# Dynamic time warping and a quantised MLP on one core: meeting rows gathered by TensorE, the chain of the meeting rearranged, marks of the path's first cell in three operations

### What does this kernel compute?

```python
def align_one(small, large):              # small 64 x 256, large 512 x 256
    D = sqrt(max(|a|^2 + |b|^2 - 2 a b, 0))            # 64 x 512
    R[i, j] = D[i, j] + min(R[i-1, j], R[i, j-1], R[i-1, j-1])
    # from (63, 511) back to (0, 0): the least of diagonal, up, left
    expanded[j] += small[i]  for every cell (i, j) of the path
x = x + align_one(ctx_1024, layernorm(x))              # x 8 x 512 x 256
q = layernorm(x)                    # quantised to 8 bits, as are w1, w2, b1, b2
h = relu(quant(q @ w1.T + b1))                          # 1024 wide
x = x + h @ w2.T + b2
```

### What does the change do?

Seven of the eight meeting rows are no longer summed on VectorE: TensorE multiplies each row of `R` by an identity whose lanes are masked (`lane_of_row`, made by ScalarE) and accumulates the seven in a bank, and VectorE adds the eighth to it. The slots of the forward sweep compute a diagonal in the place of a meeting row. Of `NL_more`, ScalarE makes six of nine rows. Three diagonals less stand in the chain of the meeting and none in the way back. `NL_start` is made in parts: two rows ahead of the scans, four rows in slot 38 and three in slot 37, between the entering marks and the scan; before, it was one row and then eight.

```diff
--- before.py
+++ after.py
@@ -43,6 +43,8 @@
 OT = D // P
 ACT_ONE, W_ONE = 16.0, 64.0
 WARM = (14, 5, 2)
+EARLY_MORE = SLOTS - 3
+MARKS_AT = {SLOTS - 2: (3, CH - 1), SLOTS - 3: (0, 3)}
 
 QMAX, QMIN = 127.0, -128.0
 
@@ -131,6 +133,7 @@
         flags_rev = XT[:, :, :, :, :].rearrange("p a u k d -> p (a u k d)").bitcast(bf16)[:, 0:SLOTS * W].rearrange(
             "p (s w) -> p s w", w=W)
         meet = sb("meet", [P, W + 1])
+        lane_of_row = sb("lane_of_row", [P, CH - 1, P])
         meet_min = sb("meet_min", [P, W])
         meet_over = sb("meet_over", [P, W])
         meet_cost = sb("meet_cost", [P, W])
@@ -205,6 +208,7 @@
         def early_sum(g, j, h):
             return (bank23, bank67)[j][h][:, 0, :] if g == 0 else early_bank[h][:, D * j:D * j + D]
 
+        met_rows = bank01[1][:, 0:W + 1]
         turn_banks = [bank01[0], bank01[1], flat4.bitcast(f32), bank5]
 
 
@@ -250,6 +254,9 @@
         back_done = sem("back_done")
         cells_done = sem("cells_done")
         own_marked = sem("own_marked")
+        lanes_marked = sem("lanes_marked")
+        rows_met = sem("rows_met")
+        more_made = sem("more_made")
         x1_ready = sem("x1_ready")
         sums_read = sem("sums_read")
         sums_copied = [sem(f"sums_copied{g}") for g in range(2)]
@@ -310,8 +317,16 @@
             dst = PB[at:at + HR, 2 * k:2 * k + 2, :, :].rearrange("i g t w -> i (g t) w")[:, h:8:2, W * cc:W * cc + W]
             queue.dma_start(dst, src).then_inc(path_in[k], 16)
 
+        def scan_count(row):
+
+            return 5 * row - 6
+
+        def flags_count(s):
+
+            return scan_count(s + 3) + 1
+
         def back_count(lo):
-            return 3 + 4 * (SLOTS - lo)
+            return 4 + 4 * (SLOTS - lo)
 
         def load_x(queue, k, a):
             queue.dma_start(X[:, tile_of(k, B // 2 * a):tile_of(k, B // 2 * a) + B // 2, :],
@@ -565,6 +580,9 @@
             for k in range(CH + 1):
                 nc.scalar.activation(order_own[:, k, :], order_back[:, :], ACT.Copy,
                                      scale=own_slot[:, k:k + 1]).then_inc(own_marked, 1)
+            for c in range(CH - 1):
+                nc.scalar.activation(lane_of_row[:, c, :], ident[:, :], ACT.Copy,
+                                     scale=last_row[:, c:c + 1]).then_inc(lanes_marked, 1)
 
 
             act.wait_ge(w_loaded, 64)
@@ -652,6 +670,10 @@
                     act.wait_ge(hq_ready, clips_of(g - 2))
                 nc.scalar.activation(h_int[:, g % 2, n, :], hidden_banks[i % 3][:, :], ACT.Identity, bias=b1_s[:, n:n + 1],
                                      scale=1.0 / W_ONE).then_inc(h_rounded, 1)
+
+            act.wait_ge(step_done, flags_count(EARLY_MORE - 1))
+            nc.scalar.activation(NL_more[:, 0:EARLY_MORE - HR + 1, :], NL[:, HR - 1:EARLY_MORE, :], ACT.Identity,
+                                 bias=shifts[:, 6:7]).then_inc(more_made, 1)
 
             for p in range(INNER):
                 lo, hi = PIECE_AT[p], PIECE_AT[p - 1] if p else SLOTS
@@ -847,11 +869,9 @@
                 steps[0] += 1
                 ins.then_inc(step_done, 1)
 
-            def meeting_row(c):
-                if c == 0:
-                    return nc.vector.tensor_scalar(meet[:, :], R[:, HR, :], last_row[:, 0:1], None, ALU.mult)
-                return nc.vector.scalar_tensor_tensor(out=meet[:, :], in0=R[:, HR + c, :], scalar=last_row[:, c:c + 1],
-                                                      in1=meet[:, :], op0=ALU.mult, op1=ALU.add)
+            def last_meeting_row():
+                return nc.vector.scalar_tensor_tensor(out=meet[:, :], in0=R[:, SLOTS - 1, :], scalar=last_row[:, CH - 1:CH],
+                                                      in1=met_rows, op0=ALU.mult, op1=ALU.add)
 
             def forward(lo, hi):
                 for s in range(lo, hi):
@@ -861,9 +881,7 @@
                         signal(nc.vector.stream_shuffle(carry[:, s:s + 1], R[:, s, W:W + 1], right))
                     signal(nc.vector.tensor_tensor(M[:, s, 1:W + 1], R[:, s, 1:W + 1], R[:, s, 0:W], ALU.min))
                     ready = steps[0]
-                    if s >= HR:
-                        signal(meeting_row(s - HR))
-                    elif s >= 2:
+                    if s >= 2:
                         signal(diagonal(s - 2))
                     v.wait_ge(step_done, ready)
                     if s == 0:
@@ -921,7 +939,8 @@
                 v.wait_ge(dve_order, own[0] - behind)
 
             v.wait_ge(step_done, scan_at[SLOTS - 2])
-            chained(meeting_row(CH - 1))
+            v.wait_ge(rows_met, 1)
+            chained(last_meeting_row())
             signal(nc.vector.tensor_tensor(M[:, SLOTS - 1, 1:W + 1], R[:, SLOTS - 1, 1:W + 1], R[:, SLOTS - 1, 0:W], ALU.min))
             chain_wait()
             chained(nc.vector.tensor_tensor(meet_min[:, :], meet[:, 1:W + 1], meet[:, 0:W], ALU.min))
@@ -932,11 +951,11 @@
             flags_at = steps[0]
             chain_wait()
             chained(nc.vector.tensor_tensor(meet_cost[:, :], meet[:, 1:W + 1], meet_over[:, W - 1::-1], ALU.add))
-            signal(diagonal(HR - 2))
+            signal(diagonal(SLOTS - 3))
             chain_wait()
             chained(nc.vector.tensor_reduce(best[:, :], meet_cost[:, :], mybir.AxisListType.X, ALU.min))
             v.wait_ge(step_done, flags_at)
-            signal(nc.vector.tensor_scalar(NL_more[:, :, :], NL[:, HR - 1:SLOTS, :], 1.0, None, ALU.add))
+            signal(nc.vector.tensor_scalar(NL_more[:, EARLY_MORE - HR + 1:, :], NL[:, EARLY_MORE:SLOTS, :], 1.0, None, ALU.add))
             chain_wait()
             chained(nc.vector.scalar_tensor_tensor(out=meet_at[:, :], in0=meet_cost[:, :], scalar=best[:, :], in1=order[:, 0, :],
                                                    op0=ALU.is_equal, op1=ALU.mult))
@@ -945,34 +964,28 @@
             chained(nc.vector.reduce_max(best_at[:, :], meet_at[:, :], mybir.AxisListType.X))
             chain_wait(1)
             chained(nc.vector.transpose(bests_T[:, 0, :], bests[:, 0, :]))
-            signal(diagonal(SLOTS - 1))
-            diagonals_at = {SLOTS - 1: steps[0]}
             chain_wait(1)
             chained(nc.vector.transpose(bests_T[:, 1, :], best_at[:, :].to_broadcast([P, TW])))
             chain_wait(1)
             chained(nc.vector.tensor_reduce(least[:, :], bests_T[:, 0, :], mybir.AxisListType.X, ALU.min))
-            signal(diagonal(HR - 1))
+            signal(diagonal(SLOTS - 1))
             chain_wait()
             chained(nc.vector.scalar_tensor_tensor(out=chosen[:, :], in0=bests_T[:, 0, :], scalar=least[:, :],
                                                    in1=bests_T[:, 1, :], op0=ALU.is_equal, op1=ALU.mult))
-            signal(diagonal(HR + 6))
-            diagonals_at[HR + 6] = steps[0]
+            signal(diagonal(SLOTS - 2))
             chain_wait()
             chained(nc.vector.reduce_max(start[:, :], chosen[:, :], mybir.AxisListType.X))
-            signal(diagonal(HR + 5))
-            diagonals_at[HR + 5] = steps[0]
+            v.wait_ge(more_made, 1)
             chain_wait()
 
             def start_at(lo, hi):
                 return nc.vector.scalar_tensor_tensor(out=NL_start[:, lo:hi, :], in0=order_own[:, lo:hi, :], scalar=start[:, :],
                                                       in1=NL_more[:, lo:hi, :], op0=ALU.not_equal, op1=ALU.mult)
 
-            v.wait_ge(step_done, diagonals_at[SLOTS - 1])
+            v.wait_ge(step_done, steps[0])
 
 
             def steps_of(s):
-                if s in diagonals_at and s < SLOTS - 1:
-                    v.wait_ge(step_done, diagonals_at[s])
                 return nc.vector.scalar_tensor_tensor(out=code[:, s, :], in0=A[:, s, :], scalar=1.0,
                                                       in1=NL[:, s, 1:W + 1], op0=ALU.add, op1=ALU.mult)
 
@@ -1078,7 +1091,7 @@
                     op0=ALU.mult, op1=ALU.add).then_inc(res_ready, t1 - t0)
 
             v.wait_ge(own_marked, CH + 1)
-            start_at(CH, CH + 1).then_inc(back_done, 1)
+            start_at(CH - 1, CH + 1).then_inc(back_done, 1)
             steps_of(SLOTS - 1).then_inc(back_done, 1)
             n = 2
             scan_n = 0
@@ -1093,11 +1106,12 @@
                     if s + 1 in PIECE_AT[INNER:]:
                         p = PIECE_AT.index(s + 1)
                         on_path(s + 1, PIECE_AT[p - 1])
-                    if HR <= s - 2:
-                        signal(diagonal(s - 2))
-                        diagonals_at[s - 2] = steps[0]
-
-                v.wait_ge(back_done, n)
+
+                entered = n
+                if s in MARKS_AT:
+                    start_at(*MARKS_AT[s]).then_inc(back_done, 1)
+                    n += 1
+                v.wait_ge(back_done, entered)
                 if s >= HR - 1:
                     nc.vector.tensor_tensor_scan(Y[:, s, :], NL_start[:, s - HR + 1, :], enter[:, s % 2, :],
```

(8 more changed lines are left out.)

### What does the profiler show before the change?

How to read it: one execution, slowest core, us unless ns; L and a number is a source line. 1 busy time by engine, 2 the same in 40 slices (tenths; PEclk the granted TensorE clock), 3 DMA queues, 4 the chain that set the end, 5 groups by cost and what they waited for, 6 DMA issues and landing times.

```text
span 179.4 us, 3483 instructions
## 1 busy us (share of the span) xinstructions
PE 110.1 (61%) x1109; PEld 76.4 (43%) x1109; DVE 152.6 (85%) x737; ACT 105.2 (59%) x195; POOL 40.4 (23%) x101
## 2 busy tenths in 40 slices
PE   6999970000167600000005979999999999999991
PEld 6799960000135300000001525665666666656671
DVE  4999968999999999999999279998899989895351
ACT  3777675799993000145050089877777786877710
POOL 7955895000000000000000000013041322222250
PEclk9999997555555895555555799999999999999999
DMA  5996008300059800020212421005463728192757
GB/s 150 354 351 208 4 11 353 135 0 0 2 200 339 285 0 0 0 74 1 73 68 79 64 33 26 0 0 62 58 64 53 81 44 96 25 114 15 105 61 177
DMA packets 19602, 16.88 MB, mean 94 GB/s; under 512 B 5760, under 2 KB 19200, under 8 KB 19456
## 3 DMA queue, kind: packets, MB, share of 16 engines
q1 hardware_dynamic: 14336, 12.69, 22.1%
q0 software_dynamic: 3808, 3.67, 17.5%
q10 hardware_dynamic: 1440, 0.30, 0.8%
HBM read 7.48 MB, written 9.18 MB: 93 GB/s over the span
## 4 chain that ended last, share of the span: by engine, by line
DVE 49%; PE 34%; POOL 6%; ACT 3%; issue 3%; DMA 2%; DVEq 0%; POOLq 0%; ACTq 0%
PE y L1346 13%; PE h L1327 8%; DVE Y L1105 6%; DVE R L873 6%; DVE stats L819 4%; PE t L1327 4%; DVE A L841 3%; DVE enter L1089 3%; PE h L1364 3%; DVE carry L861 3%; DVE bcarry L1088 3%; DVE M L862 3%; PE e L1286 3%; POOL lengths L461 3%; DMA S<-in_ctx_dram 2%
## 5 line engine op out<-in xcount | busy, mean ns | idle before, releaser
L482 POOL DMA_DIRECT2D out_dram<-E x14 | 17.0, 1217 | 127.8 <-DVE E L1073 127.8
L1346 PE MATMUL y<-w2T,XT 128*128 128x256 bf16 x256 | 37.7, 273 | 0.4 <-DVE XT L1063 0.4
L1346 PEld LDWEIGHTS y<-w2T,XT 128*128 128x128 bf16 x256 | 24.9, 98 | 14.7 <-DVE XT L1063 0.7
L1364 PE MATMUL h<-w1T 128*128 128x512 bf16 x21 | 7.2, 501 | 34.8 <-DVE XT L982 34.8
L653 ACT ACTIVATE h_int<-h,b_s 128x512 int16<-128x512 f32 x37 | 25.3, 686 | 4.9 <-PE h L1327 4.3
L1327 PE MATMUL h<-M,w1T 128*128 128x512 bf16 x74 | 21.9, 380 | 0.5 <-ACT M L646 0.4
L659 ACT ACTIVATE code<-Y,shifts 128x640 bf16<-128x640 bf16 x3 | 2.5, 830 | 29.6 <-DVE enter L1089 29.6
L1270 PE MATMUL t<-ident_bf,w_raw 128*128 128x128 bf16 x32 | 4.6, 312 | 24.5 <-ACT w_raw L587 22.9
L1063 DVE TENSOR_SCALAR XT<-h_int 128x1024 bf16<-128x1024 int16 x28 | 12.1, 440 | 8.6 <-ACT h_int L653 8.6
L1364 PEld LDWEIGHTS h<-w1T 128*128 128x128 bf16 x21 | 2.4, 123 | 39.3 <-DVE XT L982 35.7
L653 ACT ACTIVATE h_int<-t,b_s 128x512 int16<-128x512 f32 x19 | 13.0, 686 | 3.2 <-PE t L1327 3.0
(11 more groups left out here) (231 smaller groups left out, 290.2 us busy)
## 6 DMA issues: line engine op xcount, KB each, us to landing
X<-in_x_dram SPq DMA_DIRECT2D x8, 512.0 KB, 8.9
out_dram<-b_s SPq DMA_DIRECT2D x7, 512.0 KB, 5.6
out_dram<-E POOLq DMA_DIRECT2D x14, 256.0 KB, 4.5
w_raw<-in_L_ffn_w_dram SPq DMA_DIRECT2D x2, 1024.0 KB, 5.9
S<-in_ctx_dram SPq DMA_DIRECT2D x1, 512.0 KB, 4.0
out_dram<-E SPq DMA_DIRECT2D x4, 128.0 KB, 2.8
path_dram<-A SPq DMA_DIRECT2D x3, 160.0 KB, 1.8
path_dram<-XT SPq DMA_DIRECT2D x3, 160.0 KB, 1.9
```

The source lines that it names most:

```text
L482: nc.gpsimd.dma_start(tiles_out[:, b:b + 2, quad_of(g), :], res[:, g % 2, 2 * h:2 * h + 2, :], accum_op=ALU.add).then_inc(out_stored[g % 2 ...
L1346: mm = nc.tensor.matmul(bank67[t // 2][:, t % 2, :], hq[:, g % 2, n, t * P:t * P + P], w2T[:, n, :], start=(n == 0 and not bias), stop=(n ...
L1364: nc.tensor.matmul(bank01[1][:, :], w1T[:, 0, 0:P], w1T[:, 0, 0:512], start=True, stop=True)
```

### What were the times without the change?

| what | value |
|---|---|
| time, median of 3 runs | 181.6 us (181.44 to 181.76) |
| the profiled execution | 181.27 us |
| its span | 179.4 us |
| VectorE busy | 152.6 us (85%) |
| TensorE busy, multiplying | 110.1 us (61%) |
| ScalarE busy | 105.2 us (59%) |
| chain that ended last | DVE 49%, PE 34%, POOL 6% |

### What did the forecast say?

VectorE was taken to set the end alone where the change acts. Terms -0.40 -0.15 -0.08 -0.13 +0.1 gave about -0.7 us, so 180.9 us, range 180.4 to 181.5 us; faster by over 0.2% 0.80.

### Did it help?

The edit saved 0.56% of the run time.

The changed kernel takes 181.03 us (median of 11 runs, 180.39 to 181.37) beside 181.96 us for the kernel before in the same comparison (11 runs, 181.44 to 182.22). The ratio is 0.9944, with a 95% interval of 0.9929 to 0.9959: 0.4% to 0.7% faster. The time lies in the range forecast, 0.1 us above the 180.9 us named. The forecast started from 181.6 us, though, and the kernel before took 181.96 us here: the saving was 0.93 us by the medians and not 0.7 us.

What follows compares the result with a forecast made beforehand.

Steps and rivals of the forecast that it cites:

- VectorE alone sets the end there: Where the change acts, VectorE goes row by row without a gap; what it saves before 96 us moves the end equally.
- Meeting rows: Forward sweep: a slot takes 0.13 us with a diagonal, 0.19 us with a meeting row; six slots and about half: -0.40 us.
- Marks: `NL_start` in parts: +0.07 us ahead of the scans, +0.47 us in two gaps, 0.67 us taken away: net -0.13 us.
- the second row ahead of the scans: Start of the way back: two rows of marks made before the scans cost +0.07 us.
- The five slots of the way back that lost their diagonal: Diagonals there were filler in a wait that remains; with the meeting chain's diagonals about -0.15 us together.
- Chain: Meeting, last forward scan to first scan back: transpose -0.10, `NL_more` -0.08, second row +0.07, hop +0.1 us: about 0.0 us.
- a diagonal before a ready transpose: Meeting chain: one diagonal stood before a transpose that was ready, and its removal gives 0.10 us.
- the smaller `NL_more`: Meeting chain: ScalarE makes six of nine rows of `NL_more`, -0.08 us.
- the hop to TensorE: Last of seven full-precision products before the last sum, which reads a bank: +0.1 us, perhaps +0.3 us.
- The clock: Strongest rival: TensorE's fourteen dummies stay at the lower clock, 6.0 us not 5.32; about 181.9 us; no chance of its own.

### Why was the prediction right?

**The main cause.** The kernel is faster because VectorE's sequence, from the first forward scan to the marks of the path that release TensorE's dummies, is 0.63 us shorter (61.98 to 61.35 us by the traces), 0.35% of the time, and the end hangs on it. Two pieces carry it: the forward slots without meeting rows (-0.41 us) and the start of the way back, with the marks in emptied gaps (-0.24 us). With the meeting rows gathered by TensorE, but the marks put back as they were, the kernel took 0.9957 of the time before (95% interval 0.9942 to 0.9971); with the marks alone it took 1.0000 (0.9984 to 1.0016), with both 0.9944 (0.9929 to 0.9959). So the runs show the gathering; the share of the marks shows in the traces alone. The runs of the changed kernel gave 0.56%, and the 0.2% beyond the traces has no place that was found (see the end of this section).

**"VectorE alone sets the end there" was right.** TensorE's products and ScalarE's copies, added to the kernel before without moving VectorE's operations, gave 0.9993 and 1.0005 each alone. Both together gave 0.9981, about as far from 1 as the unedited kernel came apart from itself in the other direction (1.0018). With the meeting rows gone from VectorE too, and the marks put back, its sequence was another 0.44 us shorter, which would be 0.24%, and the kernel took 0.28% less than with copies and products alone. Behind the marks VectorE is not alone: TensorE's next products, which add the context rows, were released by the loads of the path from DRAM in four of nine profiled executions and by the end of the dummies in five. Both start from VectorE's marks.

**Meeting rows, forecast -0.40 us, were -0.41 us.** The forecast was six slots at 0.06 us and a half one. A slot had held 0.19 us for a summed row and now holds 0.13 us for a diagonal. It is the difference between two fillers that pays, not the whole operation: the diagonal must be computed somewhere.

**Marks, forecast -0.13 us with the second row ahead of the scans, were that.** The operation over eight rows had held VectorE 0.68 us. Four and three rows in the gaps before two scans, forecast at 0.27 and 0.20 us beyond what the gap hides, moved the scans from 0.25 us to 0.54 and 0.47 us behind the entering marks, 0.29 and 0.22 us. The first two intervals between scans back changed by -0.39 and +0.19 us, -0.20 us together, and the second row ahead added 0.07 us up to the first scan back. The five slots of the way back that lost their diagonal gave 0.04 us, where the forecast had about 0.05 us, and the piece is -0.24 us.

**Chain, the mis-sized term.** The forecast for the piece from the last forward scan to the first scan back was -0.10 us for a diagonal before a ready transpose, -0.08 us for the smaller `NL_more`, +0.07 us for the second row and +0.1 us for the hop to TensorE: about 0.0 us. Measured: +0.05 us. The transpose came 0.10 us and `NL_more` 0.10 us earlier, the hop cost 0.10 us, the second row 0.07 us, and two steps near the end grew. From `least` to `chosen` it took 0.23 us where it had been 0.19 us, with the same diagonal between. From `start` to the marks it had been 0.23 us before, with a diagonal between:

```profile
67.17 0.18 DVE L961 TENSOR_REDUCE start<-chosen 128x1 f32<-128x32 f32 x1
67.27 0.21 DVE L841 TENSOR_TENSOR A<-R,M 128x64 bf16<-128x64 f32 x1
67.40 0.28 DVE L967 SCALAR_TENSOR_TENSOR NL_start<-order_own,start,NL_more 128x65 bf16<-128x65 f32 x1
```

It took 0.29 us (66.86 to 67.15) in the changed kernel, without the diagonal. The forecast counted no gain for this diagonal, but no loss either. Two things changed there: the diagonal is gone, and a wait for ScalarE's part of `NL_more` was added, although that part had ended at 64.86 us. The second is a likely cause that the forecast left out. The three kernels that had one wait for finished work added in front of the last two slots' marks took 0.46, 0.46 and 0.47 us from the last scan back to these marks; the other six took 0.39 to 0.40 us:

```profile
96.75 0.36 DVE L1105 TENSOR_TENSOR_SCAN Y<-NL,bcarry,enter 128x65 bf16<-128x65 bf16 x1
97.15 0.20 DVE L980 TENSOR_SCALAR A<-Y 128x128 bf16<-128x128 bf16 x1
```

```profile
96.79 0.36 DVE L1115 TENSOR_TENSOR_SCAN Y<-NL,bcarry,enter 128x65 bf16<-128x65 bf16 x1
97.25 0.20 DVE L990 TENSOR_SCALAR A<-Y 128x128 bf16<-128x128 bf16 x1
```

The first two lines are of the kernel before, the others of the kernel with products and lane copies. In front of the last sum a second wait cost nothing (0.38 us behind the scan with six rows gathered, as before), so such a wait isn't dear everywhere. Whether the wait or the missing diagonal costs the 0.06 us from `start` to the marks wasn't tried.

**The hop, forecast +0.1 us, was +0.10 us.** The forecast held that the last product would end a little too late for the sum. With the seventh product left out, the last sum started 0.38 us behind the last scan and not 0.48 us. So the product's end held it.

**The clock, named as the way to the other side, did not eat the gain, but it does move the time.** The forecast said that dummies at the lower clock to their end would eat it. In the profiled execution of the changed kernel the clock rose before their end, and they took 5.58 us against 5.32 us. Among nine profiled executions of all kernels they took up to 5.87 us, in the kernel before with copies and products added. The clock rose at different times in two executions of the unedited kernel too, so it widens the spread of every kernel here.

**What stays open.** The forecast was 0.7 us, the traces locate 0.63 us, the medians differ by 0.93 us. Two readings of the 0.3 us beyond the traces are left. Either it is spread between sets of runs, since the kernel before differed from itself by 0.18%, about 0.3 us. Or the copies and products pay together by a way that no stage shows: 0.19% for them (181.53 us, ratio 0.9981) and 0.35% for VectorE's sequence make 0.54%, where 0.56% was measured, and with the marks put back 0.19% and 0.26% make 0.45%, where 0.43% was measured. Each of the two alone gave nothing clear of noise, and the runs don't decide.

That the time came out 0.1 us from the 180.9 us named is in part luck: the forecast took the kernel before at 181.6 us, 0.36 us less than it took beside the changed one, and the saving 0.23 us smaller than the medians show.

### What carries over to other kernels?

In a sequence where one engine waits on its own results, price an operation by the slot it holds, not by its duration, and ask what stands in that slot afterwards. Moving work to another engine pays there by emptying gaps, and a second change may pay only with these: here the marks alone lengthened VectorE's sequence by 0.10 us and with the emptied gaps shortened it by 0.16 us. Count the waits that such a move adds as well: one for work that had long been done went with 0.06 us more in one place and with nothing in another. Where the expected gain is half a per cent, compare the same stretch in the traces, which repeated within 0.1 us, and run the unchanged kernel against itself once before believing a difference of 0.2%.

### What did the runs show of the hardware?

- Fourteen equal 512-column products took 4.84 to 5.87 us, by where the clock rose from 1.2 to 2.4 GHz among them. At 4.84 us they were no gain: TensorE then stood 0.53 us until the path's loads had landed.
- The end from the start of VectorE's last two operations, with the last of four stores of 128 KB behind them, took 3.45 to 4.46 us in nine executions; it is the largest spread of any stage and no kernel changed it.
- A 65-column full-precision product is two records with a weight load each, here at the lower clock, of 417 to 477 ns and 285 to 338 ns. From the start of the scan that makes the last gathered row (63.02 us) to the start of the last sum (64.22 us) 1.20 us passed, against 0.72 + 0.38 = 1.10 us without the seventh product: the hop to TensorE and back nearly fits behind one further scan.
- One added wait of VectorE for work of another engine that had long been done: 0.46 to 0.47 us from the last scan back to the last marks in three kernels with it, 0.39 to 0.40 us in six without.
